# Output projection, dispatch and expert stage of an attention and mixture-of-experts layer in another order

**Trace summary.** The page is one execution under the profiler, slowest core; times in us unless marked ns, Lnnn a source line. Parts: engine busy times, 40 slices in busy tenths (PEclk is TensorE's granted clock), DMA queues, the critical chain, the costliest instruction groups (busy, mean ns, idle before and its releaser), DMA issues.

```text
span 1953.3 us, 23996 instructions; the slowest of 8 cores (1908.7 to 1953.3 us)
## 1 busy us (share of the span) xinstructions
PE 1531.4 (78%) x8305; PEld 792.0 (41%) x8305; DVE 783.6 (40%) x1101; ACT 628.7 (32%) x838; POOL 335.5 (17%) x363
## 2 busy tenths in 40 slices
PE   4789999989799897998537773319978969789970
PEld 2445555545455454553113332104433434344430
DVE  0277777756677564777503225001111101101104
ACT  0156566645455454555501111001111111111114
POOL 4010101000000000101120100213322324223310
PEclk8999999999999898999868886659988989899985
DMA  9999999999999999999996326993598996999539
GB/s 121 173 120 116 117 120 113 120 113 123 116 115 120 114 120 115 115 115 111 185 199 159 120 83 133 173 167 65 144 299 248 296 284 159 295 278 239 149 47 362
DMA packets 73316, 310.74 MB, mean 159 GB/s; under 512 B 19568, under 2 KB 19696, under 8 KB 57456
## 3 DMA queue, kind: packets, MB, share of 16 engines
q0 software_dynamic: 66000, 267.03, 81.2%
q1 hardware_dynamic: 7200, 42.18, 5.7%
HBM read 607.03 MB, written 121.63 MB: 373 GB/s over the span
## 4 chain that ended last, share of the span: by engine, by line
PE 62%; DMA 20%; another core or an unknown queue 6%; issue 4%; DVE 4%; ACT 3%; POOL 1%; ACTq 0%; DVEq 0%; POOLq 0%; SPq 0%
PE pb L274 60%; DMA y_rows<-ost,sidx 9%; DMA xg<-x_rows,gidx 6%; DMA xT<-x_t 4%; ACT ex L989 1%; DVE fst L891 1%; DVE acc L626 1%; PE pb L490 1%; ACT ybuf L1040 1%; ACT ost L1076 1%; DMA y_rows<-ybuf 1%; DVE mx L588 1%; PE pb L515 0%; POOL xT L1139 0%
## 5 line engine op out<-in xcount | busy, mean ns | idle before, releaser
L274 PE MATMUL pb<-xT,wqk 128*128 128x512 bf16 x1536 | 397.2, 394 | 91.4 <-DMA wqk<-wqk_t 52.8
L989 ACT ACTIVATE ex<-pb,mq 128x1024 bf16<-128x1024 f32 x256 | 284.9, 1116 | 294.2 <-PE pb L274 287.7
L626 DVE TENSOR_TENSOR acc<-acc,ex 128x1024 f32<-128x1024 f32 x224 | 273.8, 1222 | 111.3 <-ACT ex L989 108.1
L274 PEld LDWEIGHTS pb<-xT,wqk 128*128 128x128 bf16 x1536 | 153.1, 101 | 282.7 <-issue 119.8
L274 PE MATMUL pb<-wv,xT 128*128 128x256 bf16 x2048 | 257.5, 276 | 1.5 <-ACT vbuf L957 1.3
L274 PEld LDWEIGHTS pb<-wv,xT 128*128 128x128 bf16 x2048 | 201.6, 99 | 59.9 <-issue 6.0
L1076 ACT ACTIVATE ost<-pb,gate 128x512 f32<-128x512 f32 x92 | 62.5, 688 | 361.7 <-PE pb L274 204.6
L274 PE MATMUL pb<-xT,aoT 128*128 128x512 bf16 x512 | 138.6, 439 | 43.1 <-DMA xT<-wo_t 42.8
L274 PE MATMUL pb<-w_b,xgT 128*128 128x512 bf16 x704 | 157.0, 381 | 19.4 <-DMA w_b<-we_bf,widx 19.4
L274 PE MATMUL pb<-w_a,xgT 128*128 128x512 bf16 x768 | 170.3, 380 | 0.2 <-DVE xgT L874 0.2
L274 PE MATMUL pb<-ex,vbuf 128*128 128x512 bf16 x512 | 153.7, 382 | 7.6 <-ACT ex L989 7.6
(11 more groups left out here) (148 smaller groups left out, 1398.2 us busy)
## 6 DMA issues: line engine op xcount, KB each, us to landing
we_bf<-we_t POOLq DMA_DIRECT2D x72, 1024.0 KB, 96.5
wqk<-wqk_t POOLq DMA_DIRECT2D x15, 1024.0 KB, 78.6
w_a<-we_t POOLq DMA_DIRECT2D x6, 2048.0 KB, 53.9
w_b<-we_t POOLq DMA_DIRECT2D x6, 2048.0 KB, 40.5
xT<-x_t POOLq DMA_DIRECT2D x32, 256.0 KB, 38.3
xT<-wo_t POOLq DMA_DIRECT2D x8, 1024.0 KB, 85.4
ybuf<-x_rows SPq DMA_DIRECT2D x8, 1024.0 KB, 10.7
y_rows<-ybuf SPq DMA_DIRECT2D x8, 1024.0 KB, 3.9
```

The lines of the kernel that those rows point to most:

```text
L274: return t.matmul(o, lhsT, rhs, start=first, stop=last, skip_group_check=True)
L626: v.tensor_tensor(acc.ap(), acc.ap(), ex[i % 4].ap(), ALU.add).then_inc(sem.dve_acc, 1)
L989: s.activation(ex[i % 4].ap(), pb[spair(h, kc)].ap(), AF.Exp, bias=mq[h % 2].ap(), scale=SCALE).then_inc(sem.act_exp, 1)
```

**Old kernel.**

| | before |
|---|---|
| time, median of 3 | 1958.45 us (1954.9 to 1963.19) |
| the profiled execution, its own time | 1955.3 us |
| its span on the slowest core (7), and the cores' range | 1953.3 us, 1908.7 to 1953.3 us |
| PE, DVE, ACT, POOL busy | 78%, 40%, 32%, 17% of the span |
| mean granted TensorE clock, core 7 | 0.893 |
| indexed and direct loads, gathers and scatters (queue 0) | 267.03 MB, 81.2% of 16 engines |

**Reference program.**

```python
x = L0_attn_x                                    # (4, 2048, 2048)
q, k, v = proj(Wq, bq), proj(Wk, bk), proj(Wv, bv)   # 16 heads of 128
q, k = _apply_rotary(q, cos, sin), _apply_rotary(k, cos, sin)
attn = softmax(einsum('bhqd,bhkd->bhqk', q, k) * HD ** -0.5)
out = einsum('bhqk,bhkd->bhqd', attn, v)
x = _layernorm(x + einsum('bsd,ed->bse', out, Wo) + bo)

routing_weights = sigmoid(x @ Wg.T)              # 8 experts
_, top_k_index = top_k(routing_weights + bias, 2)
top_k_weights = take_along_axis(routing_weights, top_k_index)
top_k_weights /= top_k_weights.sum(axis=-1)
h1 = einsum('th,efh->tef', x, W1)                # FFN = 1024
h3 = einsum('th,efh->tef', x, W3)
g = silu(h1) * h3 * expert_w[:, :, None]
x = _layernorm(x + einsum('tef,ehf->th', g, W2))
```

**Modification.** The transposes and the router matmuls of a row tile become two steps that are placed between projection halves, ScalarE makes both copies of the transposed tile (VectorE one of the last tile alone), `ybuf` has three buffers, and the lists lie in other memory. Chunks 0 and 1 both use the upward set, and chunks 2, 3, 4, ... take the downward and upward set in turn; VectorE has seven more small steps to work out the chunk numbers, and exchanges are allowed for chunks up to the 17th even where fewer are filled. GpSimd issues loads and gathers in another order.

```diff
-DS_OH, DS_ONP, DS_END = 15, 43, 58
+DS_OH, DS_ONP, DS_END = 15, 47, 65
 NSEQ = 23
+SEQ_SET = [0, 0] + [(n + 1) % 2 for n in range(2, NSEQ)]
+SEQ_IDX = [SEQ_SET[:n].count(SEQ_SET[n]) for n in range(NSEQ)]
...
-    ybuf = [at(f"ybuf{i}", kb * K, D, F32) for i, kb in enumerate((168, 176, 152, 160))]
+    ybuf = [at(f"ybuf{i}", (160 + 8 * i) * K, D, F32) for i in range(3)]
...
-    onp = at("onp", 160 * K, 16 * 128, BF16)
-    rhd = at("rhd", 164 * K, 16 * 5 * NSEQ, BF16)
-    jcm = at("jcm", 164 * K, 64 * 7, F32)
+    onp = at("onp", 56 * K, 16 * 128, BF16)
+    rhd = at("rhd", 60 * K, 16 * 5 * NSEQ, BF16)
+    jcm = at("jcm", 60 * K, 64 * 7, F32)
...
-    def pe_router(t, tt):
+    def pe_xT(t, tt):
 
         t.wait_ge(sem.dve_x1, tt + 1)
         if tt == 0:
             t.wait_ge(sem.act_ao, 2 * NH)
             t.wait_ge(sem.gld, 48)
         else:
-            t.wait_ge(sem.act_xT, tt)
-            t.wait_ge(sem.dve_xT, tt)
+            t.wait_ge(sem.act_xT, 2 * tt)
         for dc in range(NDC):
             ins = t.transpose(tbank(6 + dc // 8)[:, (dc % 8) * 128:(dc % 8) * 128 + 128],
                               A(x1b[tt % 2], dc * 128, 128), id_bf.ap())
             if dc % 8 == 7:
                 ins.then_inc(sem.pe_xT, 1)
+
+    def pe_router(t, tt):
         for dc in range(NDC):
-            if dc == 0:
-                t.wait_ge(sem.act_xT, tt + 1)
-            elif dc == 8:
-                t.wait_ge(sem.dve_xT, tt + 1)
+            if dc % 8 == 0:
+                if tt == 7 and dc == 8:
+                    t.wait_ge(sem.dve_xT, 1)
+                else:
+                    t.wait_ge(sem.act_xT, 2 * tt + dc // 8 + 1)
             ins = pe_mm(t, bank(4)[:, tt * 8:tt * 8 + 8], A(x1T, dc * 128, 128),
                         A(wg_sb, dc * NE, NE), tt == 0 and dc == 0, dc == NDC - 1)
         ins.then_inc(sem.pe_lg, 1)
...
-        gr = n % 2
+        gr = SEQ_SET[n]
...
+        for tt in range(8):
+            pe_oproj(t, 2 * tt)
+            if tt >= 2:
+                pe_router(t, tt - 2)
+            pe_oproj(t, 2 * tt + 1)
+            if tt >= 1:
+                pe_xT(t, tt - 1)
+        pe_router(t, 6)
+        pe_xT(t, 7)
...
-    def dve_x1T(v, tt):
-        v.wait_ge(sem.pe_xT, 2 * tt + 2)
-        if tt > 0:
-            v.wait_ge(sem.pe_lg, tt)
+    def dve_x1T(v):
+        v.wait_ge(sem.pe_xT, 16)
+        v.wait_ge(sem.pe_lg, 7)
         v.tensor_copy(A(x1T, 1024, 1024), tbank(7)).then_inc(sem.dve_xT, 1)
...
-        v.wait_ge(sem.yst, 16 * 4)
-        v.wait_ge(sem.yso, 16 * 5)
...
+            if tt > 0:
+                act_x1T(s, tt - 1, 0)
+                act_x1T(s, tt - 1, 1)
             s.wait_ge(sem.dve_mv, tt + 1)
             s.activation(A(m8, 2, 1), A(m8, 1, 1), AF.Ln,
                          bias=eps_c.ap()).then_inc(sem.act_lnv, 1)
             s.wait_ge(sem.act_lnv, tt + 1)
             s.activation(A(m8, 3, 1), A(m8, 2, 1), AF.Exp,
                          scale=-0.5).then_inc(sem.act_rstd, 1)
-            s.wait_ge(sem.pe_xT, 2 * tt + 1)
-            if tt > 0:
-                s.wait_ge(sem.pe_lg, tt)
-            s.copy(A(x1T, 0, 1024), tbank(6)).then_inc(sem.act_xT, 1)
             s.wait_ge(sem.dve_nmr, tt + 1)
-            s.activation(ybuf[tt % 4].ap(), ybuf[tt % 4].ap(), AF.Identity,
+            if tt == 7:
+                act_x1T(s, 7, 0)
+                s.wait_ge(sem.pe_lg, 8)
+                s.activation(sig.ap(), bank(4)[:, 0:64], AF.Exp,
+                             scale=-1.0).then_inc(sem.act_sig, 1)
+            s.activation(ybuf[tt % 3].ap(), ybuf[tt % 3].ap(), AF.Identity,
                          bias=A(m8, 4, 1), scale=A(m8, 3, 1)).then_inc(sem.act_yn, 1)
-        s.wait_ge(sem.pe_lg, 8)
-        s.activation(sig.ap(), bank(4)[:, 0:64], AF.Exp, scale=-1.0).then_inc(sem.act_sig, 1)
...
+    def act_x1T(s, tt, j):
+        s.wait_ge(sem.pe_xT, 2 * tt + j + 1)
+        if tt > 0:
+            s.wait_ge(sem.pe_lg, tt)
+        s.copy(A(x1T, j * 1024, 1024), tbank(6 + j)).then_inc(sem.act_xT, 1)
...
-        g.wait_ge(sem.act_ao, 2 * NH)
-        g.memset(A(ohx, 64, 8), 0.0).then_inc(sem.pool_z, 1)
         for c in range(2):
             pool_first(g, 0, c)
         pool_bias(g, 0)
         pool_bias(g, 1)
-        pool_first(g, 0, 2)
+        g.wait_ge(sem.pe_pv, 16 * NH)
+        for c in range(2, 4):
+            pool_first(g, 0, c)
+        g.wait_ge(sem.act_ao, 2 * NH)
+        g.memset(A(ohx, 64, 8), 0.0).then_inc(sem.pool_z, 1)
         for tt in range(2, 8):
             pool_bias(g, tt)
-        g.wait_ge(sem.yst, 16 * 4)
-        pool_first(g, 0, 3)
         g.wait_ge(sem.pe_o, 16)
-        pool_first(g, 1, 0)
-        pool_first(g, 1, 1)
+        for c in range(3):
+            pool_first(g, 1, c)
+        g.wait_ge(sem.cv, 16 * 72)
         g.wait_ge(sem.x1st, 16 * 4)
         g.wait_ge(sem.x1so, 16 * 4)
         g.wait_ge(sem.dve_step, DS_END)
         pool_gather(g, 0, lim_x)
-        g.wait_ge(sem.cv, 16 * 72)
         for c in range(4):
-            g.wait_ge(wls[0][c], 16)
-            pool_weights(g, 0, c, lim_w)
-        pool_first(g, 1, 2)
-        pool_first(g, 1, 3)
-        for c in range(4, 6):
-            pool_first(g, 0, c)
+            pool_next(g, 0, c, lim_w)
         g.wait_ge(sem.pe_xgT, 2)
         pool_gather(g, 1, lim_x)
+        g.wait_ge(sem.yst, 16 * 4)
+        g.wait_ge(sem.yso, 16 * 5)
+        pool_first(g, 0, 4)
+        g.wait_ge(sem.pe_h1, 1)
+        for c in range(2):
+            pool_weights(g, 1, c, lim_w)
+        g.wait_ge(sem.pe_xgT, 4)
+        pool_gather(g, 2, lim_x)
+        g.wait_ge(sem.pe_h3, 1)
+        for c in range(2, 4):
+            pool_weights(g, 1, c, lim_w)
+        pool_first(g, 0, 5)
         for c in range(4, 6):
-            pool_first(g, 1, c)
-        for c in range(4):
-            g.wait_ge(wls[1][c], 16)
+            pool_next(g, 0, c, lim_w)
+        pool_first(g, 1, 3)
+        g.wait_ge(sem.pe_xgT, 6)
+        pool_gather(g, 3, lim_x)
+        for c in range(2):
+            pool_next(g, 2, c, lim_w)
+        g.wait_ge(sem.pe_h1, 2)
+        for c in range(2):
+            pool_weights(g, 3, c, lim_w)
+        pool_scatter(g, 0, lim_y)
+        for c in range(2, 4):
+            pool_next(g, 2, c, lim_w)
+        g.wait_ge(sem.pe_w2, 4)
+        for c in range(4, 6):
             pool_weights(g, 1, c, lim_w)
-        for n in range(2):
-            for c in range(4, 6):
-                g.wait_ge(wls[n][c], 16)
-                pool_weights(g, n, c, lim_w)
-        for n in range(NSEQ):
+        pool_first(g, 1, 4)
+        g.wait_ge(sem.pe_h3, 2)
+        for c in range(2, 4):
+            pool_weights(g, 3, c, lim_w)
+        pool_first(g, 1, 5)
+        for n in range(2, NSEQ):
             if n + 2 < NSEQ:
...
+            pool_scatter(g, n - 1, lim_y)
+            if n == 2:
+                for c in range(4, 6):
+                    pool_next(g, 2, c, lim_w)
...
+    def pool_next(g, n, c, lim_w):
+
+        g.wait_ge(wls[SEQ_SET[n]][c], 16)
+        pool_weights(g, n, c, lim_w)
...
-        for tt in range(4):
-            if tt == 1:
+        for tt in range(3):
+            if tt == 2:
                 s.wait_ge(sem.act_ao, 2 * NH)
             s.dma_start(ybuf[tt].ap(), d_xr[tt]).then_inc(sem.res, 16)
             s.wait_ge(sem.res, 16 * (tt + 1))
-            if tt == 1:
-                s.dma_start(dcst.ap(), d_dc).then_inc(sem.dcst, 16)
+        s.dma_start(dcst.ap(), d_dc).then_inc(sem.dcst, 16)
...
-            if 1 <= tt < 5:
+            if 1 <= tt < 6:
                 if tt % 2 == 1:
                     s.wait_ge(sem.yst, 16 * (tt // 2 + 1))
                 else:
                     s.wait_ge(sem.yso, 16 * (tt // 2 + 1))
-                s.wait_ge(sem.res, 16 * (tt + 3))
-                s.dma_start(ybuf[(tt - 1) % 4].ap(), d_xr[tt + 3]).then_inc(sem.res, 16)
+                s.wait_ge(sem.res, 16 * (tt + 2))
+                s.dma_start(ybuf[(tt - 1) % 3].ap(), d_xr[tt + 2]).then_inc(sem.res, 16)
...
-    n = np.arange(NSEQ)
-    c[:, C_PAR:C_PAR + NSEQ] = n % 2
-    c[:, C_OFF:C_OFF + NSEQ] = np.where(n % 2 == 0, n // 2, -1 - n // 2)
+    back, idx = np.array(SEQ_SET), np.array(SEQ_IDX)
+    c[:, C_PAR:C_PAR + NSEQ] = back
+    c[:, C_OFF:C_OFF + NSEQ] = np.where(back == 0, idx, -1 - idx)
```

More of the change, by code:

```diff
@@ L163, in build_program @@
     od_ = at("od_", T_ + 3648, 64, F32)
+    fr_ = at("fr_", 59 * K, 64, F32)
     sel = at("sel", T_ + 3904, 16 * NSEQ, BF16)
@@ L475, in pe_dispatch @@
         t.wait_ge(sem.dve_step, DS_ONP)
-        t.wait_ge(sem.act_xT, 8)
-        t.wait_ge(sem.dve_xT, 8)
+        t.wait_ge(sem.act_xT, 15)
+        t.wait_ge(sem.dve_xT, 1)
         for c in range(16):
@@ L504, in pe_h @@
                 t.wait_ge(sem.dve_xgT, 2 * n + dc // 8 + 1)
-                t.wait_ge(wls[gr][2 * w + dc // 8], 16 * (n // 2 + 2))
+                t.wait_ge(wls[gr][2 * w + dc // 8], 16 * (SEQ_IDX[n] + 2))
             for q2 in range(2):
@@ L523, in pe_w2 @@
```

(74 more changed lines are left out.)

**Effect.** Faster: a run takes 5.1% less time than it did.

| | before | after |
|---|---|---|
| time, median of 4 runs each, same chip | 1956.68 us | 1856.28 us (1853.29 to 1866.04) |
| ratio, 95% interval | | 0.9494 (0.9448 to 0.9540) |
| the profiled execution, its own time | 1955.3 us | 1853.29 us |
| span of its slowest core | 1953.3 us (core 7) | 1851.7 us (core 1) |
| mean granted TensorE clock of that core | 0.893 | 0.911 |

The kernel became 5% faster, about 100 us. Moved bytes stayed the same: 310.74 and 310.75 MB.

The account below looks back on a forecast made before the run. It took a serial chain to bound the output projection and DMA the start of the experts; gains of 37 + 5 + 9 + 25 + 15 = 91 us, less 8, gave 1875 us, range 1825 to 1912.

Parts of the forecast that it names:

- the start of the experts: Behind the lists: second chunk uses weights already arrived, its gather issued ahead of the loads; 25 us gained.
- 37 us for the gaps: Output projection, between a tile's transposes and the next matmuls: about 5 us of each of seven gaps goes, 37 us summed.
- 5 us for the clock: Output projection: matmuls of a busier TensorE may run at a higher clock, for 5 us more.
- TensorE's new place for the router: Output projection: half a tile of projection between transposes and router removes about 5 us of each gap, 35 to 40 us.
- The wait of 11.8 us for a store: VectorE behind the last tile: the lists' other place removes it, small steps cost 1 to 2 us; 9 us gained.
- The later exchanges of experts: From 1310 us on: adjacent exchanges of the two sets move apart, as far as each core's counts allow; 15 us gained.
- the way to the other side: Expert stage: both sets' exchanges fall on the slowest core, DMA waits return all the gain and more; 1975 us, slower 0.04.
- The deduction of 8 us: Output projection: earlier weight loads meet the ybuf transfers, so 8 us are taken off the summed gain.

**Why the prediction was right, and where its terms were off.**

The forecast was 1875 us (1825 to 1912), faster; measured were 1856.28 us, a ratio of 0.9494 (0.9448 to 0.9540). Direction, range and the two stages were right. Several terms of the sum were not of the right size, and one was wrong.

**Main cause: the output projection's chain over three engines went off the path.** Before, TensorE transposed a tile and then waited for VectorE's half of the copy, and VectorE did this only behind the next tile's x1, which waited for ScalarE's statistics, these for its pass over ybuf, and this for ScalarE's own half of the copy. That cost 5.3 us of pause in each tile. With both orders of before put back the projection took 147.9 us instead of 99.4 us, as in the kernel before (147.8 us), and all else stayed. These 48.4 us are half of the gain of 95.3 us up to the last chunk; the start of the experts, told below, is most of the other half.

**The forecast of 37 us for the gaps and 5 us for the clock was short by 6 us, mostly in the clock.** On core 7 TensorE's idle time in the projection fell by 33.0 us: seven pauses of 5.3 us went, and waits of 4.7 us around the last tile remain. The rest, 15.8 us, is busy time of the same instructions, whose granted clock rose from 0.86 to 0.98: 72 matmuls took 16.84 us while the pauses held the clock at 0.86, and 14.17 us at 1.00. The clock's term was mis-sized, 5 for 16 us, and the gaps' a little the other way, 37 for 33.

**Which engine's order was the cause was told only in part.** The prediction named TensorE's new place for the router. With it alone, ScalarE and VectorE working in their old order, the projection takes 102.1 us; with the new order of ScalarE and VectorE alone 109.8 us, against 147.8 us before and 99.4 us with both. Either would have brought most.

**The wait of 11.8 us for a store ahead of the lists of rows was taken as a gain of 9 us; it was worth none by itself.** That step failed. The stage up to the lists did get 4.9 us shorter, but with the wait put back into the changed kernel the lists came 6.4 us later and the first expert matmul only 0.2 us later in the same account, because the first gather stands behind three weight loads in the DMA queue. Issued later, it landed after 9.5 us instead of 16.4 (medians of eight cores). Such loads were issued at the end of the projection before the change too.

**The start of the experts brought 38.7 us, not 25.** The mechanism was the forecast one: the second chunk works on weights that are in, and its gather isn't behind loads. With the expert stage of before on the changed projection 30.9 us of the stage behind the router came back; with the gather ahead of the loads, but chunks 0 and 1 on two experts, 17.2 us did. The other 14 us between the kernel before and the changed one with the old expert stage (666.9 to 652.8 us behind the router) were left out of the prediction: one more piece of weights is now loaded ahead of the projection, so that seven of the twelve first pieces, not six, are issued before the first gather, and the second gather stood behind three loads (36.48 us) instead of four (48.17 us). That the early loads make up most of these 14 us was read from the chains, not run alone.

**The later exchanges of experts brought the median core nothing, where 15 us were forecast, and moved time between cores.** From chunk 1 to chunk 22 the median core took 515.9 us before and 516.0 us after. But core 7, the slowest before, took 538.4 us before and 507.5 after, and core 0 took 509.2 and 527.0; with the old sequence of the sets put back core 7 had its 536.4 us again. Without these 30.9 us core 7 would have ended at about 1870 us instead of 1839.3, later than core 1 with 1851.7; so, as an estimate from these spans, they were worth about 18 us of the kernel's time. The term of 15 us thus came near what the slowest core got, but by luck: the prediction had not worked out on which core the exchanges move apart, and the 12 to 18 us more on cores 0 and 6 cost nothing because these cores end some 15 us before the slowest. Why core 7 gains stays open. That the exchanges would fall on the slowest core and return all the gain, the way to the other side that the prediction named, didn't happen.

**The deduction of 8 us for loads meeting the ybuf transfers wasn't needed.** During the projection a ybuf load took 8.6 us to land instead of 5.1, and a store 10.9 instead of 3.9 (medians), but TensorE's chain has no wait for either in six tiles at 15.11 us: three buffers were enough.

**What to carry to other kernels.**

Where TensorE waits for a small copy, follow what the copying engine does ahead of it in its own program: a copy placed behind the next tile's work drags that tile's whole chain in. Either move the copy ahead or give TensorE half a tile of other work in between; here each alone got 79 to 95% of the gain, so the simpler one would do. Price a short, regular pause twice, as idle time and as matmuls at a lower clock. And a wait in front of a transfer was worth nothing here while loads filled the transfer's queue: look at what is queued ahead of it before counting the wait as a gain. Last, where the slowest core sets the time, read a stage on each core: a median that stands still can hide 30 us on the core that counts.

**What was not expected of the hardware.**

- Two pauses of 0.86 and 0.57 us in every 16.84 us left the granted clock at 1.00 (45.71 us busy of 50), while two of 0.86 and 4.45 us in every 23.4 us held it at 0.86 (37.90 of 50); the clock was a third of the projection's gain (15.8 of 48.8 us on core 7).
- All eight cores of the changed kernel had a granted clock of 1.00 from 1060 to 1110 us of their spans, each with TensorE busy for at least 49.6 of the 50 us; and a chunk of experts without a wait took 22.06 us on every core.
- More transfers during the projection cost TensorE nothing that the trace shows: with a DMA share of 0.66 instead of 0.28 (207 instead of 106 GB/s on core 3) it was busy 50.00 of 50 us.
